# Moving the tiles of a decoder layer in SBUF: the gate's weights behind the identity, and 1920 unused bytes in front

## The diff under test

The tile `w_gate` (240 float32r per partition, 960 bytes) is made behind `ident` and not between `w_dn` and `rows`. So `rows`, `wt`, `wb`, `h`, `h_hi`/`h_lo`, `g_hi`/`g_lo`, `stage` and `ident` lie 960 bytes lower against the weights; the tiles behind `w_gate` keep their place against them. A tile `margin` of 480 float32 (1920 bytes), which nothing reads or writes, is made in front of all tiles of both parts, so that everything lies 1920 bytes higher. All tiles between the two x tiles and `rows`, and from `rows` to `stage`, have sizes that are multiples of 2048 bytes. After the change they begin at multiples of 2048 bytes. No instruction is added, removed or reordered.

```diff
@@ feed_forward
         w_dn = [sb(f"w_dn_{s}", [P, UNITS, ET, H], F32R) for s in ("hi", "lo")]
-        w_gate = sb("w_gate", [P, KT * C * 16 + 112], F32R)
         rows = sb("rows", [P, H], F32R)
...
         stage = sb("stage", [P, STAGES, PIECE])
         ident = sb("ident", [P, P], F32R)
+        w_gate = sb("w_gate", [P, KT * C * 16 + 112], F32R)
         row_space = sb("row_space", [64, S])
@@ decoder_layer
     with ExitStack() as sems:
 
+        sems.enter_context(nc.sbuf_tensor("margin", [P, 480], F32))
         xt = [sems.enter_context(nc.sbuf_tensor(f"x_parts_{s}", [P, KT, S], F32R)) for s in ("hi", "lo")]
```

## The program it belongs to

```python
for j in range(2):
    gate = xt @ Wg[j] + bg[j]
    _, ids = top_k(gate, 6)
    in_top = one_hot(ids, 8).sum(-2) > 0
    w = softmax(where(in_top, gate, -inf), axis=-1)
    h = einsum('th,nhe->nte', xt, Wup) + bup                 # 6 experts, E = 256
    h = silu(einsum('nte,nef->ntf', h, Wsw) + bsw) * h
    eo = einsum('nte,neh->nth', h, Wdn) + bdn
    out = einsum('nth,tn->th', eo, w[:, :6])
    sh = (xt @ Wsu + bsu).reshape(-1, 2, 256)                # 2 shared units
    sh = silu(sh @ Wsa + bsa) * sh
    out = out + sh.reshape(-1, 512) @ Wsd + bsd
    xt = res + out
```

## Baseline

| | |
|---|---|
| three runs | 1484.59, 1486.11, 1489.80 us |
| the profiled execution | 1487.19 us, its span 1485.5 us |
| TensorE busy, matmuls | 1399.6 us (94%), 6856 |
| VectorE, ScalarE, GpSimd busy | 869.6, 537.3, 182.4 us |
| TensorE's granted clock, mean | 0.979 of full speed |
| DMA | 106.70 MB, mean 72 GB/s |

### Its profile

How to read it: one execution, slowest core, us unless ns; L and a number is a source line. 1 busy time by engine, 2 the same in 40 slices (tenths; PEclk the granted TensorE clock), 3 DMA queues, 4 the chain that set the end, 5 groups by cost and what they waited for, 6 DMA issues and landing times.

```text
span 1485.5 us, 19925 instructions
## 1 busy us (share of the span) xinstructions
PE 1399.6 (94%) x6856; PEld 1129.8 (76%) x6856; DVE 869.6 (59%) x1938; ACT 537.3 (36%) x1185; POOL 182.4 (12%) x200
## 2 busy tenths in 40 slices
PE   7889989978998869999999999999999999999997
PEld 5667767866886647888888888888888888888885
DVE  5666486566657658754546554456454545544655
ACT  2773395277268325323122213112222212212321
POOL 2322131132213115510000000000000000000000
PEclk9989999989999979999999999999999999999999
DMA  7713550750473034400011100110200101110000
GB/s 262 188 34 115 189 138 28 223 170 18 127 233 80 0 115 124 117 29 29 15 57 35 65 0 1 43 56 2 70 30 1 36 8 57 65 36 1 33 11 29
DMA packets 50991, 106.70 MB, mean 72 GB/s; under 512 B 6048, under 2 KB 11936, under 8 KB 49232
## 3 DMA queue, kind: packets, MB, share of 16 engines
q1 hardware_dynamic: 50896, 105.56, 23.6%
HBM read 73.99 MB, written 31.56 MB: 71 GB/s over the span
## 4 chain that ended last, share of the span: by engine, by line
PE 61%; DVE 1%; ACT 0%; DMA 0%; issue 0%; SPq 0%; POOLq 0%; POOL 0%; DVEq 0%
PE acc L1343 23%; PE ring L1272 23%; PE ring L1332 12%; PE ring L1296 1%; PE ring L1319 1%; PE acc L1389 1%; PE acc L1362 0%; DMA stage<-in_Wsu 0%; PE ring L1414 0%; DVE stats L1543 0%; DVE stage L1539 0%; DVE h_lo L1484 0%; DVE g_lo L1503 0%; DVE h L1497 0%; SPq L1128 0%
## 5 line engine op out<-in xcount | busy, mean ns | idle before, releaser
L1245 ACT ACTIVATE ring<-ring,b_sw 128x512 f32<-128x512 f32 x128 | 84.7, 662 | 386.8 <-PE ring L1332 386.8
L1497 DVE TENSOR_TENSOR h<-h,ring 128x512 f32<-128x512 f32 x128 | 87.5, 684 | 214.8 <-ACT ring L1245 214.7
L1272 PE MATMUL ring<-x_parts_hi,w_up_hi 128*128 128x512 f32 x512 | 201.8, 394 | 1.7 <-DVE w_up_lo L1455 1.3
L1272 PE MATMUL ring<-x_parts_lo,w_up_hi 128*128 128x512 f32 x512 | 200.7, 392 | 0.0
L1272 PE MATMUL ring<-x_parts_hi,w_up_lo 128*128 128x512 f32 x512 | 200.0, 391 | 0.0
L1231 ACT ACTIVATE h<-ring,b_up 128x512 f32<-128x512 f32 x128 | 88.3, 690 | 216.0 <-PE ring L1272 198.9
L475 ACT ACTIVATE a_probs<-a_probs,a_ntop 128x512 f32<-128x512 f32 (+3 forms) x256 | 140.6, 552 | 31.1 <-DVE a_ntop L812 17.6
L808 DVE CUSTOM_DVE_ANT_0 a_probs<-a_s,a_dist 128x512 f32<-128x512 f32 (+3 forms) x256 | 110.2, 487 | 60.4 <-PE a_s L662 51.3
L1483 DVE CAST h_hi<-h 128x512 fp32r<-128x512 f32 x128 | 54.5, 426 | 129.4 <-ACT h L1231 129.3
L1272 PEld LDWEIGHTS ring<-x_parts_hi,w_up_hi 128*128 128x128 f32 x512 | 96.5, 188 | 23.7 <-DVE w_up_lo L1455 2.0
L1272 PEld LDWEIGHTS ring<-x_parts_hi,w_up_lo 128*128 128x128 f32 x512 | 96.6, 189 | 20.8
(11 more groups left out here) (213 smaller groups left out, 2715.9 us busy)
## 6 DMA issues: line engine op xcount, KB each, us to landing
qk_parts<-a_nat SPq DMA_DIRECT2D x32, 512.0 KB, 3.1
a_stack_q<-qk_parts SPq DMA_DIRECT2D x48, 256.0 KB, 5.1
a_stack_k<-qk_parts SPq DMA_DIRECT2D x48, 256.0 KB, 6.4
wb<-expert_weights SPq DMA_DIRECT2D x48, 256.0 KB, 3.6
a_probs_t<-in_xt SPq DMA_DIRECT2D x4, 1024.0 KB, 4.8
a_x<-in_x SPq DMA_DIRECT2D x4, 1024.0 KB, 8.5
x_rows<-a_x SPq DMA_DIRECT2D x16, 256.0 KB, 6.2
stage<-x_rows SPq DMA_DIRECT2D x16, 256.0 KB, 4.8
```

The costliest lines, as they stand in the source:

```text
L1245: act.activation(z[:], z[:], ACT.Silu, bias=b_sw[:, sw_of(u), m:m + 1]).then_inc(s_silu, 1)
L1272: mm = pe.matmul(bank(c, (f"h{m}", u))[:], w_up[a][:, u, k, m * P:(m + 1) * P], xt[b][:, k, :], start=(k == 0 and n == 0), stop=(k == KT - ...
L1497: dve.tensor_tensor(h[:, m, :], h[:, m, :], bank(c, (f"z{m}", u))[:], ALU.mult).then_inc(s_zread, 1)
```

## Expected

TensorE was taken to bound the feed-forward part. Gains of 4.5 + 4.5 + 1.0 = 10 us took 1486.1 us to 1476; half a microsecond for starts at multiples of 2048 gave 1475.5 us, range 1464 to 1485.

## Measured

Change in run time: -0.9%.

The changed kernel takes 1472.91 us (median of six runs, 1470.59 to 1475.51), against 1485.35 us for the kernel before in the same sittings (six runs, 1483.42 to 1489.80). The ratio is 0.991, 95% interval 0.9893 to 0.9928: it is faster by 0.7 to 1.1%; the medians differ by 12.4 us.

The account below looks back on a forecast made before the run.

Parts of the forecast that it names:

- The bound: Feed-forward part from 530 us on: TensorE, busy for 934.82 of 955 us, sets the time, so all gain shows.
- The reading of the slow pace: Swish and down products: a displaced moving operand costs about 5.8 ns, a displaced stationary one 1.3 ns per matmul.
- The terms of the sum: Eight passes: swish 4.5 us, even-pass down 4.5 us, odd-pass down 1.0 us, together 10 us.
- a clean floor: Up products, x_parts moving and w_up standing: 227.5 ns each, both operands in the region in front of w_gate.
- The even-pass and swish products: 768 swish and 768 even-pass down matmuls gain 5.8 ns each, 4.5 + 4.5 us.
- the odd-pass ones: 768 down matmuls of odd passes, g standing, gain 1.3 ns each, 1.0 us.
- The margin: Tiles in front move by 1920 bytes onto multiples of 2048: half a microsecond, and a wider range on the low side.
- The way to no gain: g and h slow because VectorE writes and reads them meanwhile; time stays 1486 us; chance of within 0.3%: 0.19.
- Attention: Part before 530 us, TensorE busy for 464.76 us: might gain a little from starts at multiples of 2048.

## Review

### Why the prediction was right, and which of its steps failed

The main cause of the measured gain is the distance between the two tiles that a matmul reads: the moving one, whose 512 columns it streams, and the standing one, which is loaded as weights. Before, h and g, the activations of the swish and the down products, lay 960 bytes off from the weights (192 within 256), and the 768 swish products and the 768 down products in which g moves took 233.3 ns each; with all large tiles a multiple of 256 bytes apart they take 226.7 ns. That is 10.2 us of the 13.6 us that the feed-forward part became shorter. Moving the gate's tile alone gave the whole gain, 1470.53 us; the unused 1920 bytes in front alone gave nothing, 1486.51 us, a ratio of 0.9998 (0.9978 to 1.0018). The forecast of 1475.5 us, 1464 to 1485, holds, but partly by luck: this change takes away both h's and g's own start of before and their distance from the weights, so a wrong reading of the cost and the right one forecast nearly the same gain.

- **The bound.** The prediction took TensorE to bound the feed-forward part and every nanosecond of pace to show in the end. This held: busy time there fell by 14.0 us, the part itself by 13.6 us, with the same matmuls in the same order and the same granted clock of 0.99.
- **The reading of the slow pace.** From blocks of 24 matmuls that took 5.60 us (g moves), 5.49 us (g stands, w_dn moves) and 5.46 us (neither h nor g takes part) the prediction read that a displaced moving tile costs 5.8 ns and a displaced standing tile 1.3 ns, each by its own start. This step failed. With every large tile put at the 1088 bytes at which h and g had been slow, the kernel took 1474.45 us, and all products ran at 226.7 ns; the own-start reading had it at 1498 us or more. The displacement that counts is that of one tile against the other, and the two sizes are the two signs of one distance: g moving 192 above the weights costs 6.7 ns; w_dn moving 192 below g, which within 256 is 64 above, costs 2.1 ns.
- **The terms of the sum.** Because it took the 227.5 ns of the up products, in which x_parts moves, for a clean floor, the prediction gave them no gain and counted the others from there: 4.5 + 4.5 + 1.0 = 10 us. The floor was 226.7 ns. The up products won 1.3 us in all, with their own distance unchanged at zero. Their blocks stood right behind slow swish blocks, and in the kernel with x_parts displaced it was the down block behind the slow up block that showed 5.46 in place of 5.44 us. The even-pass and swish products were undersized by 0.8 ns each (1.3 us together), the odd-pass ones by 0.8 ns (0.6 us). Together that is the 3 us between the sum and the measured paces.
- **The margin.** Half a microsecond and the lower part of the range were given to the move of all tiles onto multiples of 2048. The runs show nothing for it: with the margin alone every pace stayed as before to the last digit printed, and without it every pace was as good as with it.
- **The way to no gain.** The prediction's rival was that g and h are slow because VectorE writes and reads them meanwhile. With x_parts, which VectorE leaves alone through most of a pass, displaced by 64 bytes from w_up, the slow 5.60 us for 24 moved to the up products and h and g stayed fast; the kernel took 1482.68 us. In the changed kernel, too, VectorE writes and reads h and g as before (it is busy for 871.3 us, 869.6 before), and they are fast. The rival is refuted.
- **Attention.** The feed-forward part began at 540.17 us before and 537.15 us after. This is not a gain of the layout: of the kernels with the margin alone and with all tiles at 1088 it began at 542.43 and 542.10 us, of the one without a margin at 537.08 us, and in attention the distances between its own tiles were the same in all of these. It goes roughly with the granted clock of the stretch up to 530 us: 0.96 before and 0.97 after, 0.95 and 0.96 in the two late ones, 0.97 in the kernel without a margin. The kernel before alone took from 1480.64 us at a mean clock of 0.984 to 1492.91 us at 0.974. The medians of the runs hold this scatter too, so their difference, 12.4 us, need not be the 13.6 us of the one pair of traces. At one mean clock, 0.981, four runs of the kernel before took 1483.77 to 1484.01 us and one of the changed kernel 1470.59 us.

The Trainium skill, "SBUF — State Buffer", section "Who interferes with whom", gives TensorE two independent read ports, one for the moving operand and one for the weight load, and says that it never waits on anyone. The runs agree that VectorE's accesses did not set the pace; but a pace that depends on the distance between TensorE's own two operands is not what two fully independent reads would show, and here the measured paces decide.

What stays open is the mechanism below this. No run tells whether the moving tile meets its own weights or the load of the next ones, which in nearly all matmuls here lie at the same distance; and of the distances that are no multiple of 64 only 32 below was tried.

### What to carry to other kernels

When TensorE is the bound, compare the pace of equal matmuls whose operands come from different tiles, by the distance of their starts in a row of them and not by their modelled duration: a difference of 2 or 3% in one kind of product can be one of placement, and here it was mended without adding an instruction. Put small or odd-sized tiles behind the large ones, so that the tiles that meet in a float32r matmul of 512 columns start a multiple of 256 bytes apart; a common offset of all of them (0, 128 or 1088 bytes) did not matter. To find out which of two coupled moves did the work, run each alone: here the one that looked like the more thorough measure, the margin, did nothing.

### What the runs showed of the hardware

The time that a float32r matmul of 128 x 512 took over its best pace of 226.7 ns, in a row of such matmuls in stretches with a mean granted clock of 0.99, by the start of the moving tile less the start of the standing one, within 256 bytes:

| distance within 256 | seen with | block | over the best pace, per matmul |
|---|---|---|---|
| 0 | distances 0, 256, 512, 1024 | 5.44 us for 24 | 0 |
| 64 | 64, and -960, -192 | 5.49 to 5.51 us for 24 | 2.1 to 2.9 ns |
| 128 | 128 | 2.78 to 2.79 us for 12 | 5.0 to 5.8 ns |
| 192 | 960, 192, and -64 | 5.59 to 5.60 us for 24 | 6.3 to 6.7 ns |
| 224 | -32 | 5.59 to 5.60 us for 24 | 6.3 to 6.7 ns |

The rows of 128 and 224 rest on one run each; swish products with a mix of 128 and 64 took 2.77 to 2.80 us for 12 in another. The figures are means over a block: of three successive down products at a distance of 64 in the kernel before, the starts are 229, 232 and 226 ns apart (medians). In no case did the weight loads take longer (187 to 189 ns each, in all layouts). And a block at distance zero right behind a block of 5.60 or 2.80 us is about 0.02 us longer than 5.44 us; in every layout without such long blocks this was gone.

The changed kernel has the distances of the table within one tile as well. Each pair of gate products (L1296, x_parts moving) reads a slice of `w_gate` 64 bytes behind that of the pair before; the distances within 256 are 0, 192, 128 and 64:

```profile
661.29 0.45 PE ring L1296 x2
...
662.42 0.47 PE ring L1296 x2
...
663.58 0.46 PE ring L1296 x2
...
664.72 0.46 PE ring L1296 x2
```

The paces of the table would give these pairs 0.45, 0.47, 0.46 and 0.46 us, as measured. With differences of only 0.01 to 0.02 us this speaks for the address of the slice that a matmul reads, and does not prove it; the tile's start stands for that address here because in the large tiles every slice begins a multiple of 256 bytes behind it.
